# Adapter kernel on one core: norms 1 and 3 on GpSimd, ScalarE's work in another order, the last two tiles stored by SyncE and ScalarE

## The chip, the cores and the metric

One core of a Trainium2 chip runs the whole program. The metric is the device time of one execution in microseconds; less is better.

## The reference

`x` is (64, 32, 512) fp32: 64 sequences of 32 tokens. Two layers, each added to its input:

```python
# layer 0: one 512x512 weight, quantized against a codebook of 64 values
lora_delta = lora_B @ lora_A * 0.5
cb = codebook / clip(max(abs(codebook)), 1e-8)
normalized = (weight + lora_delta) / exp(scale_log)          # scale per row and 128 columns
thresholds = (cb[:-1] + cb[1:]) * 0.5
quantized = cb[searchsorted(thresholds, normalized)]
w = (quantized - normalized) + normalized
x = x + x @ (w * scale + lora_delta).T
# layer 1: each sequence picks one of 16 weights of 512x512
x = x + einsum('bsi,boi->bso', x, weight1[adapter_ids])
```

## The kernel before

Every fp32 product is done as three products of a high and a low part (high·high, low·high, high·low), so a group of matmuls is 3 x 4 = 12.

**Layer 0.** The weight has four row blocks m = 0..3 of 128, the tokens four chunks c = 0..3 of 512 (16 sequences, sorted by adapter; SyncE and ScalarE gather them by 64 KB transfers, `gather`, L276). For each block VectorE makes the norm in PSUM (`normalise`, L755: two operations of 128x512), then picks the quantized value: ScalarE makes 8 masks (`masks_of`, L487) and VectorE does 8 predicated copies (`pick`, L733). In block 0 each pick is preceded by a `hit` (L693) that finds the codebook value of a step in 64 columns. `finish_block` (L767) is four operations and makes the effective weight; ScalarE rounds it to the high part (`w0_high`, L501) and VectorE subtracts for the low part (`w0_low`, L776). GpSimd makes the low parts of the token chunks (`x_low`, L387; for chunks 1 and 3 the high part too), adds the unit matrix to adapters 0 to 3 (`eye`, L394) and sets the start value of each block (`first_q`, L382). TensorE runs 16 groups (m, c) in the order of `L0_ORDER` (L51) at line L879; 14 matmuls on zeros run ahead of them (L911). ScalarE evicts each group (`x1_out`, L505).

**Layer 1.** 23 tiles of 128 tokens, each with one of 16 adapters (in order, 1, 1, 1, 2, 1, 1, 1, 3, 3, 1, 2, 1, 2, 1, 1, 1 tiles). An adapter's 1 MB of weights is loaded into a ring of 8 (`load_w`, L471; adapters 4 to 7 land where the token chunks lay, so each waits for the last group of its chunk), gets the unit matrix added (`eye`, L800, L265), is rounded by ScalarE (`w_high`, L514, L522) and split by VectorE (`w_low`, L804, L269). A tile's rows are split by VectorE in two operations (`split_tile`, L813, lines L822 and L824), multiplied by 12 matmuls (L929), copied out of PSUM by ScalarE (`result`, L524: first the 128 row numbers, L528, then the tile, L529) and scattered by GpSimd's indirect DMA (`store`, L429, L433). VectorE works ahead of TensorE by up to four tiles; `EYE_AFTER` and `LOW_AFTER` (L60, L61) say after which adapter's tiles it prepares which weights.

Each engine works through its own program in the order in which it is written; semaphores tie them together.

Of the kernel before, what the change touches and what calls it, by code (L numbers as in the profile page):

```python
# [8 lines left out]
I32 = mybir.dt.int32  # L9
# [7 lines left out]
B = 64  # L17
# [21 lines left out]
WARM = 14  # L39
PAD_SLOTS = 8  # L40

# [9 lines left out]
L0_ORDER = (("all", 0, 0), ("all", 0, 1), ("all", 1, 0), ("all", 1, 1), ("all", 0, 2), ("all", 1, 2),  # L51
            ("all", 2, 0), ("all", 2, 1), ("all", 2, 2), ("all", 0, 3), ("all", 1, 3), ("all", 2, 3),
            ("all", 3, 0), ("all", 3, 1), ("all", 3, 2), ("all", 3, 3))
# [6 lines left out]
EYE_AFTER = {a: a + 4 for a in range(NA - 4)}  # L60
LOW_AFTER = {a: a + 1 for a in range(3, NA - 1)}  # L61
assert sorted(EYE_AFTER.values()) == sorted(LOW_AFTER.values()) == list(range(FIRST, NA))

def adapter_mlp(nc, x, codebook, ids, w0, scales, lora_a, lora_bt, w1, out):
    ctx = ExitStack()
    with ctx:
# [13 lines left out]
        assert FIRST + CHUNKS == RING and CB * BLK == ROW  # L81

# [56 lines left out]
        end_i = sb("end_i", [1, NA], I32)  # L139
        off_i = sb("off_i", [1, NA], I32)  # L140
# [28 lines left out]
        order_ps = ps_v[0:1, 64:64 + B]  # L169
        count_ps = ps0[0:NA, 2, 0:1]  # L170
# [15 lines left out]

        cmax_ready = sem("cmax_ready")
# [33 lines left out]
        sum_ready = sem("sum_ready")  # L221
        norm_ready = sem("norm_ready")
# [26 lines left out]
        stored = [sem(f"stored{i}") for i in range(YB)]  # L249

# [38 lines left out]

        def count_tiles(eng):  # L290
            return eng.value_load(tiles_i[0:1, 0:1], min_val=B // TB, max_val=MAX_TILES)
# [10 lines left out]
        @block.sync  # L302
        def _(sp):
            sp.dma_start(cbk[:, :], codebook.rearrange("(a n) -> a n", a=1).broadcast_to([P, NC])).then_inc(cb_in, 16)
            sp.dma_start(ids_row[:, :], ids.rearrange("(a n) -> a n", a=1).broadcast_to([B, B])).then_inc(ids_row_in, 16)
            load_scale(sp, 0, 0, 1)
            load_w0(sp, 0, 0, 1)

            sp.wait_ge(cb_in, 16)
            load_scale(sp, 1, 1, 2)  # L310
            load_w0(sp, 1, 1, 2)
            sp.wait_ge(order_ready, 1)
            gather(sp, 0, 0, CB, order_of(sp, 0, 0, CB))
            gather(sp, 1, CB // 2, CB, order_of(sp, 1, CB // 2, CB))
            for c in (2, 3):
                gather(sp, c, 0, CB, order_of(sp, c, 0, CB))

        @block.gpsimd
        def _(pool):
# [77 lines left out]

            pool.wait_ge(last_val_ready, 1)
            first_q(0)
            load_scale(pool, 2, 2, K)  # L400
            load_w0(pool, 2, 2, K)
# [4 lines left out]
            first_q(1)  # L406
            first_q(2)
            g.memset(x1[:, :, B * S:], 0.0)
            delta_one(0)
            first_q(3)  # L410
            x_low(0)
            x_low(1)
            delta_one(1)
            delta_one(2)
            delta_one(3)
            x_low(2)
# [9 lines left out]
            tiles_n = count_tiles(pool)  # L426
# [17 lines left out]
            later_n = pool.value_load(tiles_i[0:1, 1:2], min_val=B // TB - 2, max_val=MAX_TILES - 2)  # L444
# [7 lines left out]
            for h in range(YB):  # L452
                pool.wait_ge(stored[h], (tiles_n + (YB - 1 - h)) // YB * 16)
                pool.sem_inc(y_taken, 1)

        @block.scalar
        def _(act):
# [23 lines left out]
            def delta_out(m):  # L481
                act.wait_ge(delta_ps, m + 1)
                if m == 0:
                    act.wait_ge(sum_ready, 1)
                activation(delta[:, m, :], deltas[m], ACT.Copy, scale=0.5).then_inc(delta_ready, 1)  # L485

            def masks_of(m, begin, end):  # L487
                act.wait_ge(norm_ready, m + 1)
# [25 lines left out]
            def w_high(a):  # L514
                act.wait_ge(eye_ready, a + 1)
                if a == 0:

                    act.wait_ge(norm_ready, K)
# [5 lines left out]
            def result(t1):  # L524
                act.wait_ge(tiles_done, t1 + TILE_BUFS)
                act.wait_ge(y_free, t1)
                at = bass.ds((t1 + (YB - 1)) % YB, 1)
                activation(row_now[:, at], row_i[:, bass.ds(t1 - 1, 1)], ACT.Copy).then_inc(row_ready, 1)  # L528
                activation(y[:, at, :], ps_y[:, at, :], ACT.Copy).then_inc(y_ready, 1)  # L529

            act.wait_ge(order_ps_ready, 1)
            activation(order_i[:, :], order_ps, ACT.Copy, bias=float(B)).then_inc(order_ready, 1)
            act.wait_ge(count_ps_ready, 1)
# [11 lines left out]
            batches = order_of(act, 1, 0, CB // 2)  # L545
# [3 lines left out]
            activation(tiles_i[:, 1:2], end_row_ps[:, NA - 1:NA], ACT.Copy, bias=-2.0)  # L549
# [3 lines left out]
            activation(pos[:, :], pos_ps, ACT.Identity, bias=rank[:, 0:1]).then_inc(pos_ready, 1)  # L553
            act.wait_ge(steps_ready, 1)
            assert KEEP == CB // 2
            for i in range(KEEP):
                masks_of(0, i, i + 1)
                gather(act, 1, i, i + 1, batches[i:i + 1])
            delta_out(0)
            scales_out(1, 1, 2)  # L560
            delta_out(1)
            x_high(0)
            w0_high(0)
            masks_of(1, 0, 2)
            delta_out(2)
            masks_of(1, 2, 4)
            delta_out(3)
            masks_of(1, 4, 6)
            scales_out(2, 2, K)
            masks_of(1, 6, KEEP)  # L570
            x1_out(0, 0)
            load_w(0)
            x1_out(0, 1)
            load_w(1)
# [3 lines left out]
                       bias=row_base[:, 0:1]).then_inc(row_ready, 1)  # L578
            w0_high(1)
            masks_of(2, 0, 1)  # L580
            x_high(2)
            masks_of(2, 1, 4)
            x1_out(1, 0)
            load_w(2)
            masks_of(2, 4, 6)
            x1_out(1, 1)
            load_w(3)
            masks_of(2, 6, KEEP)
            x1_out(0, 2)
            w0_high(2)  # L590
            masks_of(3, 0, 3)
            x1_out(1, 2)
            masks_of(3, 3, 5)
            x1_out(2, 0)
            masks_of(3, 5, KEEP)
            x1_out(2, 1)
            w_high(0)
            x1_out(2, 2)
            w0_high(3)
            w_high(1)  # L600
            x1_out(0, 3)
            w_high(2)
            x1_out(1, 3)
            w_high(3)
            x1_out(2, 3)
# [13 lines left out]
            rows_done(3)  # L619
            last_of_chunk(1)  # L620
            last_of_chunk(2)
            last_of_chunk(3)
            rows_done(MAX_TILES - 3)

            begin = 1
            for a in range(NA):
# [9 lines left out]
                if a in EYE_AFTER:  # L636
                    w_high(EYE_AFTER[a])

        @block.vector
        def _(dve):  # L640
# [31 lines left out]
            link(v.tensor_scalar(cb[:, :], cbk[:, :], cmax[:, 0:1], None, ALU.mult))  # L672
# [20 lines left out]
            def hit(r, to):  # L693
                return v.scalar_tensor_tensor(more_hit[:, r, :], key[:, :], steps[:, r:r + 1], cb[:, :], ALU.is_equal,  # L694
                                              ALU.mult, accum_out=to)

            hit(KEEP - 1, step_cb[:, KEEP - 1:KEEP]).then_inc(last_val_ready, 1)
            steps_n = dve.value_load(n_steps_i[0:1, 0:1], min_val=0, max_val=NC)

            dve.wait_ge(order_ready, 1)  # L700

            def value(i):

                if i < KEEP - 1:
                    r = KEEP - 2 - i
                    hit(r, val[:, r + 1:r + 2]).then_inc(val_ready, 1)
                else:
                    v.tensor_copy(val[:, 0:1], cb[:, NC - 1:NC]).then_inc(val_ready, 1)
# [46 lines left out]
            def normalise(m):  # L755
                dve.wait_ge(delta_ps, m + 1)
                dve.wait_ge(w0_in[min(m, 2)], 16)
                if m >= 1:
# [3 lines left out]
                                       ALU.add).then_inc(sum_ready, 1)  # L762
                dve.wait_ge(inv_ready, min(m + 1, 3))
                dve.wait_ge(sum_ready, m + 1)
                v.tensor_tensor(norms[m], norms[m], inv_scale[:, m, :], ALU.mult).then_inc(norm_ready, 1)  # L765
# [21 lines left out]
            normalise(0)  # L787
            for m in range(K):
                start_block(m)
                pick(m, 0, KEEP)  # L790
                further_steps(m)
                finish_block(m)

                if m < K - 1:
                    normalise(m + 1)
                if m == 0:
                    lists()
                w0_low(m)
# [9 lines left out]
            for a in range(FIRST):  # L808
                w_low(a)

            dve.wait_ge(eye_ready, FIRST)

            def split_tile(t1, off):  # L813
                at = bass.ds((t1 + (TILE_BUFS - 1)) % TILE_BUFS, 1)
                hi = tile_hi[:, at, :].rearrange("p o (k n) -> p (o k) n", k=K)
                lo = tile_lo[:, at, :].rearrange("p o (k n) -> p (o k) n", k=K)
                begin = nc.s_assert_within(t1 * TOK + off - (OFF_BIAS + TOK), 0, PITCH - TOK,
                                           skip_runtime_bounds_check_because="slots of a tile begin before the pad")
                rows = x1[:, :, bass.ds(begin, TOK)]
# [5 lines left out]

            dve.wait_ge(ends_ready, 1)
            begin = 1
            for a in range(NA):
                end = dve.value_load(end_i[0:1, a:a + 1], min_val=1, max_val=MAX_TILES + 1)
# [11 lines left out]
        def _(pe):  # L841
# [13 lines left out]
            def layer0(part, m, c):  # L855
                if part != "low":
# [9 lines left out]
                    elif c == 3:  # L866
                        pe.wait_ge(norm_ready, K)
# [102 lines left out]
```

## Time and profile before

| | us |
|---|---|
| median of 3 runs | 158.91 (158.56 to 159.75) |
| the profiled execution, device time | 160.04 |
| the profiled execution, span of the trace | 158.3 |
| busy: TensorE, VectorE, ScalarE, GpSimd | 131.4, 118.8, 89.2, 76.9 |

The span is the stretch from the first to the last recorded event of one execution; all times of rows are counted from its start. A busy share tells how full an engine was and not whether it set the end: that is read from the chain of waits and from the idle time ahead of single instructions. The granted clock of TensorE is given as a share of 2.4 GHz: 1.00, or 0.50 for 1.2 GHz.

### The profile page before, as it was taken

How to read it: one execution, taken by the hardware profiler on the slowest of the kernel's cores; microseconds unless marked ns; L12 is line 12 of the kernel's file. 1: busy time of each engine (PE TensorE's matmuls, PEld its weight loads, DVE VectorE, ACT ScalarE, POOL GpSimd, SP SyncE). 2: the span in 40 equal slices, each digit the busy share in tenths (PEclk: the TensorE clock that was granted, in tenths of full speed). 3: DMA queues.
4: the chain of work that ended last, by engine and by line, in shares of the span. 5: the costliest groups of instructions: out<-in, count | busy, mean ns of one | idle time of the engine just before them, and what ended most of it. 6: DMA issues, size and time to landing. Idle time of an engine off the chain costs nothing.

```text
span 158.3 us, 2851 instructions
## 1 busy us (share of the span) xinstructions
PE 131.4 (83%) x540; PEld 102.4 (65%) x541; DVE 118.8 (75%) x186; ACT 89.2 (56%) x142; POOL 76.9 (49%) x72
## 2 busy tenths in 40 slices
PE   0199991972899889999999999977999999999910
PEld 0099621750677567778778888755888888788600
DVE  1578989959666889799625589998989989899200
ACT  2246952992784279697131784986236394943110
POOL 7629218992099990000000337745247635579630
PEclk9999997599569999999999999999999999999996
DMA  0957983469839300000299999799738220301211
GB/s 9 244 170 183 336 203 90 126 213 293 266 101 356 151 0 0 0 4 0 48 383 377 385 397 359 232 361 405 260 120 312 102 83 35 133 17 66 83 50 50
DMA packets 14700, 27.71 MB, mean 175 GB/s; under 512 B 2528, under 2 KB 10720, under 8 KB 12640
## 3 DMA queue, kind: packets, MB, share of 16 engines
q10 hardware_dynamic: 3696, 17.57, 30.2%
q1 hardware_dynamic: 8864, 4.77, 10.9%
q0 software_dynamic: 2128, 5.25, 9.3%
q8 instruction: 3, 0.05, 0.1%
q14 instruction: 9, 0.07, 0.1%
HBM read 23.38 MB, written 6.03 MB: 186 GB/s over the span
## 4 chain that ended last, share of the span: by engine, by line
PE 63%; DVE 16%; ACT 7%; issue 6%; DMA 3%; ACTq 1%; POOL 1%; DVEq 0%; SPq 0%; POOLq 0%
PE ps L929 40%; PE ps L879 17%; DVE q L741 5%; PE ps_n L879 4%; ACT x L494 3%; DMA ids_row<-ids 3%; PE ps_w L879 2%; DVE q L769 1%; ACT w_sb L529 1%; DVE upper L682 1%; ACT raw L478 1%; DVE more_hit L694 1%; ACT raw L485 1%; POOL result L433 1%; ACTq L279 1%
## 5 line engine op out<-in xcount | busy, mean ns | idle before, releaser
L929 PE MATMUL ps<-pairs,tile_parts 128*128 x276 | 64.0, 391 | 2.4 <-ACT w_sb L529 1.9
L433 POOL DMA_INDIRECT result<-w_sb,row_now x23 | 37.2, 1615 | 57.2 <-ACT w_sb L529 48.2
L929 PEld LDWEIGHTS ps<-pairs,tile_parts 128*128 128x128 f32 x276 | 51.4, 188 | 14.9 <-issue 4.3
L879 PE MATMUL ps<-pairs,tile_parts 128*128 128x512 f32 x156 | 43.5, 440 | 9.6 <-ACT tile_parts L503 7.9
L879 PEld LDWEIGHTS ps<-pairs,tile_parts 128*128 128x128 f32 x156 | 32.5, 212 | 20.5 <-ACT tile_parts L503 9.2
L269 DVE TENSOR_TENSOR pairs<-raw,pairs 128x2048 fp32r<-128x2048 f32 x16 | 36.3, 2284 | 0.0
L522 ACT ACTIVATE pairs<-raw 128x2048 fp32r<-128x2048 f32 x16 | 30.7, 1916 | 0.0
L741 DVE COPY_PREDICATED q<-x,ps_v 128x512 f32<-128x512 uint16 x32 | 23.7, 742 | 7.1 <-ACT x L494 6.2
L269 POOL TENSOR_TENSOR pairs<-raw,pairs 128x2048 fp32r<-128x2048 f32 x4 | 18.3, 4570 | 11.3 <-ACT pairs L499 11.1
L528 ACT ACTIVATE row_now<-row_i x23 | 4.6, 202 | 27.7 <-PE ps L929 25.4
L824 DVE TENSOR_TENSOR tile_parts<-x,tile_parts x23 | 15.9, 693 | 4.1 <-DVE tile_parts L822 3.3
L822 DVE CAST tile_parts<-x x23 | 9.7, 423 | 5.7 <-issue 3.0
L529 ACT ACTIVATE w_sb<-ps x23 | 13.8, 599 | 0.2 <-issue 0.2
L512 ACT ACTIVATE x<-ps 128x512 f32<-128x512 f32 x13 | 7.9, 606 | 10.6 <-PE ps L879 10.6
L494 ACT ACTIVATE x<-ps_n,neg_steps 128x512 bf16<-128x512 f32 x16 | 10.1, 699 | 1.6 <-DVE ps_n L765 1.6
L265 DVE TENSOR_TENSOR raw<-raw,ident 128x512 f32<-128x512 f32 x12 | 8.2, 685 | 2.7 <-DMA raw<-w_t 2.7
L494 ACT ACTIVATE x<-ps,neg_steps 128x512 bf16<-128x512 f32 x8 | 5.1, 684 | 1.9 <-DVE ps L765 1.8
L879 PE MATMUL ps_n<-pairs,tile_parts 128*128 128x512 f32 x24 | 6.0, 400 | 0.0
L887 PE MATMUL ps_v<-at_slot,i_less 64*1 64x64 f32 x2 | 0.4, 284 | 6.4 <-DVE at_slot L667 6.4
L494 ACT ACTIVATE x<-ps_w,neg_steps 128x512 bf16<-128x512 f32 x8 | 5.2, 715 | 0.8 <-DVE ps_w L765 0.8
L879 PEld LDWEIGHTS ps_n<-pairs,tile_parts 128*128 128x128 f32 x24 | 4.5, 188 | 1.2
L911 PE MATMUL ps<-zeros 128*128 128x512 bf16 x14 | 5.0, 532 | 0.1
(141 smaller groups left out, 100.8 us busy)
## 6 DMA issues: line engine op xcount, KB each, us to landing
raw<-w_t ACTq DMA_DIRECT2D x16, 1024.0 KB, 5.0
raw<-x_t SPq DMA_DIRECT2D x56, 64.0 KB, 2.8
raw<-scales SPq DMA_DIRECT2D x2, 256.0 KB, 5.0
w_sb<-w SPq DMA_DIRECT2D x2, 256.0 KB, 5.4
raw<-scales POOLq DMA_DIRECT2D x1, 512.0 KB, 5.7
w_sb<-w POOLq DMA_DIRECT2D x1, 512.0 KB, 6.8
raw<-x_t ACTq DMA_DIRECT2D x8, 64.0 KB, 4.9
result<-w_sb,row_now POOLq DMA_INDIRECT x23, 4.3
```

The costliest lines, as they stand in the source:

```text
L265: return engine.tensor_tensor(d, d, eye, ALU.add)
L269: return engine.tensor_tensor(lo, landing(s), hi.bitcast(F32), ALU.subtract)
L433: g.indirect_dma_start(rows, bass.IndirectOffsetOnAxis(row_now[:, h:h + 1], 0), y[:, h, :], None, bounds_check=B * S - 1, oob_is_err=False ...
L494: activation(masks[:, n % MASKS, :], norms[m], ACT.Relu, bias=neg_steps[:, r:r + 1]).then_inc(mask_ready, 1)
L512: activation(x1[:, m, c * D:(c + 1) * D], bank(m, c), ACT.Copy).then_inc(x1_ready, 1)
L522: activation(ring_slot(a)[0], landing(a), ACT.Copy).then_inc(w_hi_ready, 1)
L529: activation(y[:, at, :], ps_y[:, at, :], ACT.Copy).then_inc(y_ready, 1)
L741: v.copy_predicated(q[:, m, :], masks[:, n % MASKS, :].bitcast(U16), val[:, r:r + 1].broadcast_to([P, D])).then_inc(picked, 1)
L822: v.tensor_copy(hi, rows).then_inc(tile_hi_ready, 1)
L824: v.tensor_tensor(lo, rows, hi.bitcast(F32), ALU.subtract).then_inc(tile_ready, 1)
L879: last = mm(bank(m, c), w[:, m, k * P:(k + 1) * P], cols[:, :, k, :], start=(n == 0 and k == 0), stop=(n == 2 and k == K - 1))
L929: last = mm(ps_y[:, h, :], xs[:, h, k * P:(k + 1) * P], pairs[:, bass.ds(at + (low + k * D), D)], start=(n == 0 and k == 0), stop=(n == 2 ...
```

## The change

1. `normalise` of blocks 1 and 3 goes to GpSimd: two operations in SBUF on `w0_sb`, and ScalarE copies the result to PSUM (`norm_copy`). Blocks 0 and 2 stay with VectorE.
2. ScalarE copies the scaled codebook to PSUM (`cb_ps`), `hit` reads it there, and the 7 hits and a copy stand together ahead of the picks of block 0 (`values`); the read of the step count is moved behind `normalise(0)`.
3. GpSimd's loads of scales and weights of blocks 2 and 3 (2 x 512 KB) wait until token chunk 0 has landed. ScalarE gathers 12 sequences of chunk 1 and SyncE 4, instead of 8 and 8.
4. ScalarE's order is another one, and `L0_ORDER` puts (3,0), (3,1), (3,2) ahead of (1,3), (2,3). Tiles may be split as soon as their chunk and blocks are there, the first one ahead of the loop; VectorE and ScalarE prepare weights up to adapter 5 ahead of the loop. `w0_low` of blocks 0 and 2 comes after the first pick of the next block.
5. In `result` the tile is copied before its row numbers. The last two tiles are stored by plain conditional DMAs of 32 rows each: 4 + 2 from SyncE, 2 from ScalarE. GpSimd stores the 21 others.

```diff
-L0_ORDER = (... ("all", 2, 2), ("all", 0, 3), ("all", 1, 3), ("all", 2, 3), ("all", 3, 0), ("all", 3, 1), ("all", 3, 2), ("all", 3, 3))
+L0_ORDER = (... ("all", 2, 2), ("all", 0, 3), ("all", 3, 0), ("all", 3, 1), ("all", 3, 2), ("all", 1, 3), ("all", 2, 3), ("all", 3, 3))
-EYE_AFTER = {a: a + 4 for a in range(NA - 4)}
-LOW_AFTER = {a: a + 1 for a in range(3, NA - 1)}
+EYE_AFTER = {0: 6, 3: 7, **{a: a + 4 for a in range(4, NA - 4)}}
+LOW_AFTER = {0: 5, 3: 6, 6: 7, **{a: a + 1 for a in range(7, NA - 1)}}
# SyncE, after the gathers
+            places = [place(sp, tiles_n - 2, j) for j in range(TB)]
+            last_places = [place(sp, tiles_n - 1, j) for j in range(TB // 2)]
+            sp.wait_ge(y_ready, tiles_n + (YB - 1))
+            for j in range(TB):
+                store_place(sp, *places[j], bass.ds(at, 1), j).then_inc(last_stored, 16)
+            sp.wait_ge(y_ready, tiles_n + YB)
+            for j in range(TB // 2):
+                store_place(sp, *last_places[j], bass.ds(last_at, 1), j).then_inc(last_stored, 16)
# GpSimd
+            def normalise(m):
+                pool.wait_ge(w0_in[min(m, 2)], 16)
+                pool.wait_ge(delta_ready, m + 1)
+                g.tensor_tensor(w0_sb[:, m, :], w0_sb[:, m, :], delta[:, m, :], ALU.add).then_inc(pool_sum, 1)
+                pool.wait_ge(inv_ready, min(m + 1, 3))
+                g.tensor_tensor(w0_sb[:, m, :], w0_sb[:, m, :], inv_scale[:, m, :], ALU.mult).then_inc(pool_norm, 1)
             first_q(0)
-            load_scale(pool, 2, 2, K)
-            load_w0(pool, 2, 2, K)
...
+            normalise(1)
+            delta_one(0)
             first_q(2)
+            first_q(3)
+            pool.wait_ge(x_in[0], 16 * CB)
+            load_scale(pool, 2, 2, K)
+            load_w0(pool, 2, 2, K)
             g.memset(x1[:, :, B * S:], 0.0)
             x_low(0)
+            delta_one(1)
             x_low(1)
             delta_one(2)
+            x_low(2)
+            normalise(3)
# ScalarE
-                activation(row_now[:, at], row_i[:, bass.ds(t1 - 1, 1)], ACT.Copy).then_inc(row_ready, 1)
                 activation(y[:, at, :], ps_y[:, at, :], ACT.Copy).then_inc(y_ready, 1)
+                activation(row_now[:, at], row_i[:, bass.ds(t1 - 1, 1)], ACT.Copy).then_inc(row_ready, 1)
+            activation(cb_ps, cb[:, :], ACT.Copy).then_inc(cb_ps_ready, 1)
+            delta_out(0)
             act.wait_ge(steps_ready, 1)
+            masks_and_gather(0, 3)
+            delta_out(1)
             scales_out(1, 1, 2)
+            masks_and_gather(3, KEEP)
             x_high(0)
+            gather(act, 1, KEEP, ACT_SLOTS, batches[KEEP:])
+            norm_copy(1)
             masks_of(1, 0, 2)
             delta_out(2)
+            w0_high(0)
             delta_out(3)
+            masks_of(1, 2, 5)
...
             scales_out(2, 2, K)
             x1_out(0, 0)
             load_w(0)
+            x_high(2)
             w0_high(1)
+            masks_of(2, 0, 4)
# VectorE
             normalise(0)
+            steps_n = values()
             for m in range(K):
                 start_block(m)
+                if m in POOL_NORMS:
+                    pick(m, 0, 1)
+                    if m == 1:
+                        lists()
+                    w0_low(m - 1)
+                    pick(m, 1, KEEP)
+                else:
+                    pick(m, 0, KEEP)
                 further_steps(m)
                 finish_block(m)
+                if m == 1:
+                    normalise(2)
+                    w0_low(1)
+            w0_low(K - 1)
...
+            dve.wait_ge(eye_ready, FIRST)
+            for a in range(FIRST - 1):
+                w_low(a)
+            eye(FIRST)
+            w_low(FIRST - 1)
+            split_rows(1, slice(0, 1), slice(0, TOK))
```

## Rows read from the trace of the kernel before

**Rows 1.** Windows: length; busy us (instructions) of TensorE; granted clock; DMA share; GB/s
```profile
27.00:33.00 6.00, 5.95 (x15) 0.56 0.47 129
33.00:40.00 7.00, 2.58 (x10) 0.93 0.83 277
40.00:46.00 6.00, 5.74 (x14) 0.51 0.64 206
```

**Rows 2.** Chain of work that ended last: start us, us, what
```profile
57.13 10.68 PE ps L879 x44
...
73.49 8.52 PE ps L879 x36
...
84.85 16.32 PE ps L929 x72
...
109.32 38.47 PE ps L929 x168
...
148.12 3.04 PE ps L929 x12
...
152.99 0.97 POOL result L433
```

**Rows 3.** Timeline to the first matmuls: start, us, engine, instruction, idle before it
```profile
11.59 0.70 DVE L761 SCALAR_TENSOR_TENSOR ps<-ps_w,w_sb 128x512 f32<-128x512 f32 x1 [0.69 <-issue]
...
16.08 0.28 DVE L694 SCALAR_TENSOR_TENSOR more_hit<-key,steps,cb 128x64 f32<-128x64 f32 x1
...
18.40 4.97 PE L911 MATMUL ps<-zeros 128*128 128x512 bf16 x14
...
19.54 0.73 DVE L694 SCALAR_TENSOR_TENSOR more_hit<-key,steps,cb 128x64 f32<-128x64 f32 x1
19.58 0.61 POOL L385 COPY q<-step_cb 128x512 f32<-128x512 f32 x1
...
23.48 0.69 DVE L769 TENSOR_TENSOR q<-q,ps 128x512 f32<-128x512 f32 x1 [0.27 <-DVE q L741]
...
26.40 0.60 ACT L503 ACTIVATE tile_parts<-ps 128x512 fp32r<-128x512 f32 x1 [2.28 <-DVE ps L774]
```

**Rows 4.** Timeline of blocks 1 and 2
```profile
28.62 4.80 DVE L741 COPY_PREDICATED q<-x,ps_v 128x512 f32<-128x512 uint16 x6 [0.18 <-ACT x L494]
...
39.61 0.60 ACT L503 ACTIVATE tile_parts<-ps_w 128x512 fp32r<-128x512 f32 x1 [2.31 <-DVE ps_w L774]
40.26 9.91 PEld L879 LDWEIGHTS ps<-pairs,tile_parts 128*128 128x128 f32 x32 [4.21 <-ACT tile_parts L503]
...
55.12 0.60 ACT L503 ACTIVATE tile_parts<-ps_n 128x512 fp32r<-128x512 f32 x1 [2.93 <-DVE ps_n L774]
```

**Rows 5.** Timeline, GpSimd's and ScalarE's operations by size
```profile
22.20 1.91 ACT L499 ACTIVATE pairs<-raw 128x2048 fp32r<-128x2048 f32 x1 [1.59 <-DMA raw<-x_t]
...
30.64 4.58 POOL L269 TENSOR_TENSOR pairs<-raw,pairs 128x2048 fp32r<-128x2048 f32 x1
...
48.13 2.52 POOL L265 TENSOR_TENSOR raw<-raw,ident 128x512 f32<-128x512 f32 x2
```

**Rows 6.** Timeline of VectorE in layer 1, one adapter with one tile
```profile
99.67 0.42 DVE L822 CAST tile_parts<-x  x1
...
101.46 2.28 DVE L269 TENSOR_TENSOR pairs<-raw,pairs 128x2048 fp32r<-128x2048 f32 x1
...
103.66 0.42 DVE L822 CAST tile_parts<-x  x1
```

**Rows 7.** The page's DMA issues: count, KB each, us to landing; then one line's issues, ns
```profile
raw<-w_t ACTq DMA_DIRECT2D x16, 1024.0 KB, 5.0
raw<-x_t SPq DMA_DIRECT2D x56, 64.0 KB, 2.8
...
result<-w_sb,row_now POOLq DMA_INDIRECT x23, 4.3
...
L279 SPq DMA_DIRECT2D raw<-x_t x56: 332/333/1687, 8.4 to 43.5; - x56
```

More of the change, by code:

```diff
@@ L553, in _, with norm_copy, masks_and_gather @@
             activation(pos[:, :], pos_ps, ACT.Identity, bias=rank[:, 0:1]).then_inc(pos_ready, 1)
[L554 to L559 removed]
+            def norm_copy(m):
+                n = POOL_NORMS.index(m) + 1
+                act.wait_ge(pool_norm, n)
+                act.wait_ge(sum_dve, n)
+                activation(norms[m], w0_sb[:, m, :], ACT.Copy).then_inc(norm_act, 1)
+            def masks_and_gather(begin, end):
+                for i in range(begin, end):
+                    masks_of(0, i, i + 1)
+                    gather(act, 1, i, i + 1, batches[i:i + 1])
+            delta_out(0)
+            act.wait_ge(steps_ready, 1)
+            masks_and_gather(0, 3)
+            delta_out(1)
             scales_out(1, 1, 2)
[L561 removed]
+            masks_and_gather(3, KEEP)
             x_high(0)
[L563 removed]
+            gather(act, 1, KEEP, ACT_SLOTS, batches[KEEP:])
+            norm_copy(1)
             masks_of(1, 0, 2)
             delta_out(2)
[L566 removed]
+            w0_high(0)
             delta_out(3)
[L568 to L574, printed above, removed]
+            masks_of(1, 2, 5)
             act.wait_ge(lists_ready, 1)
@@ L617, in _ @@
             last_of_chunk(0)
-            rows_done(3)
+            rows_done(1)
+            w_high(3)
             last_of_chunk(1)
             last_of_chunk(2)
+            w_high(4)
+            x1_out(1, 3)
+            rows_done(1)
+            w_high(5)
+            x1_out(2, 3)
+            rows_done(1)
             last_of_chunk(3)
             rows_done(MAX_TILES - 3)
+            act.wait_ge(row_ready, 1)
+            tiles_n = count_tiles(act)
+            last_places = [place(act, tiles_n - 1, j) for j in range(TB // 2, TB)]
+            last_at = nc.snap((tiles_n + (YB - 1)) % YB, engines=[act.engine])
             begin = 1
@@ L637, in _ @@
                     w_high(EYE_AFTER[a])
+            for j in range(TB // 2, TB):
+                act.wait_ge(y_ready, tiles_n + YB)
+                store_place(act, *last_places[j - TB // 2], bass.ds(last_at, 1), j).then_inc(act_stored, 16)
+            act.wait_ge(act_stored, 8 * TB)
+            act.sem_inc(all_stored, 1)
         @block.vector
@@ L806, in w_low, with split_rows @@
                 split_low(v, a).then_inc(w_ready, 1)
[L808 to L814, printed above, removed]
+            def split_rows(t1, at, begin):
                 hi = tile_hi[:, at, :].rearrange("p o (k n) -> p (o k) n", k=K)
                 lo = tile_lo[:, at, :].rearrange("p o (k n) -> p (o k) n", k=K)
-                begin = nc.s_assert_within(t1 * TOK + off - (OFF_BIAS + TOK), 0, PITCH - TOK,
-                                           skip_runtime_bounds_check_because="slots of a tile begin before the pad")
-                rows = x1[:, :, bass.ds(begin, TOK)]
+                rows = x1[:, :, begin]
                 dve.wait_ge(tiles_done, t1)
@@ L824, in split_tile @@
                 v.tensor_tensor(lo, rows, hi.bitcast(F32), ALU.subtract).then_inc(tile_ready, 1)
-            dve.wait_ge(ends_ready, 1)
-            begin = 1
+            def split_tile(t1, off):
+                begin = nc.s_assert_within(t1 * TOK + off - (OFF_BIAS + TOK), 0, PITCH - TOK,
+                                           skip_runtime_bounds_check_because="slots of a tile begin before the pad")
+                split_rows(t1, bass.ds((t1 + (TILE_BUFS - 1)) % TILE_BUFS, 1), bass.ds(begin, TOK))
+            dve.wait_ge(eye_ready, FIRST)
[4 more added lines that the diff above has]
+            split_rows(1, slice(0, 1), slice(0, TOK))
+            dve.wait_ge(ends_ready, 1)
+            link(v.tensor_scalar(split_end_i[:, :], end_i[:, :], 2.0, None, ALU.max))
+            for a in range(FIRST + 1, MADE):
+                eye(a)
+            w_low(FIRST)
+            begin = 2
             for a in range(NA):
-                end = dve.value_load(end_i[0:1, a:a + 1], min_val=1, max_val=MAX_TILES + 1)
+                end = dve.value_load(split_end_i[0:1, a:a + 1], min_val=2, max_val=MAX_TILES + 1)
                 off = dve.value_load(off_i[0:1, a:a + 1], min_val=0, max_val=OFF_BIAS)
```

142 lines of the change are left out of this document (83 added, 59 removed).

## The prediction

> **What bounds the kernel now.** I read the chain of waits first. From 57.1 us on it is TensorE almost without a break: the rest of layer 0 up to 84.85, layer 1 up to 151.16 (148.12 + 3.04), then one store [rows 2]. A matmul of layer 0 takes 0.237 us there (8.52 / 36), one of layer 1 0.227 to 0.229 (16.32 / 72, 38.47 / 168) [rows 2]. Layer 0 has 16 x 12 = 192 matmuls, layer 1 23 x 12 = 276. So layer 0 needs 45.5 us at full clock but lasts from about 27.0 to 84.85, 57.8 us: some 12 us are lost in it, and it starts late. Layer 1 needs 9 tiles at 2.72 and 14 at 2.75, 62.9 us, and takes 66.3 (151.16 - 84.85): 3.4 us are lost. The tail, from the last matmul to the end of the span, is 158.3 - 151.16 = 7.1 us.
>
> Next, where layer 0 loses it. The timeline shows that TensorE has to wait for each block's effective weight: VectorE's finish of block 0 begins at 23.48 and the rounding that releases TensorE comes at 26.40 [rows 3]; the next two come at 39.61 and 55.12 [rows 4]. So a block costs 13.2 and 15.5 us, while a block's four groups need only 11.4 us (48 x 0.237) at full clock. The windows add that after each pause of nearly 4 us the clock is down: 0.56 in 27 to 33 and 0.51 in 40 to 46 [rows 1], where only 15 and 14 matmuls were done in 6 us instead of 25. Up to 57 us the chain belongs to VectorE (picks and finish), with ScalarE's masks between.
>
> Layer 1's loss is VectorE's: for an adapter with one tile it repeats a split of two operations, one unit matrix and one 2.28 us weight split, every 3.99 us (99.67 to 103.66) [rows 6], against TensorE's 2.72 a tile.
>
> **The change, part by part.**
>
> *Start.* `normalise(0)` waits 0.69 us for the read of the step count [rows 3]; that read now comes after it: -0.65. The hits cost 0.28 us alone, but 0.73 while GpSimd copies in SBUF [rows 3]; with the accumulator's read I take 0.38 a hit, so seven and a copy 2.9, then eight picks at 0.77 (six took 4.80, the first 0.74 long) [rows 4]. From norm 0 at 12.5: hits end at 15.5, picks at 21.7, finish from 22.0 instead of 23.48, effective weight 24.9 instead of 26.4. If reading PSUM makes a hit dearer, its bound is the 0.73: 7 x 0.35 = 2.5 us more; if nothing collides any more, 0.3 us less. I take the low side, as GpSimd's neighbours are the only cause that the rows show. The row's collision is what the Trainium skill (SBUF — State Buffer, "SBUF: two separate sides") calls an exclusive lock between GpSimd and a VectorE operation with two SBUF inputs; by it each hit is free of GpSimd, as by the row. ScalarE's `cb_ps` copy delays its small startup work by 0.25 us, covered by TensorE's LoRA products.
>
> *Block 1.* Its norm is made while block 0 is picked. GpSimd pays 2 x 1.26 us (two unit-matrix additions of the same 128x512 took 2.52) [rows 5], from about 15, so ready near 18; ScalarE's copy costs 0.6 and comes after the high part of chunk 0. VectorE saves the two operations, 1.4 us, on the path. The Trainium skill (GPSIMD Engine Reference, "Engine selection") advises VectorE for such work, as GpSimd is about twice slower with two inputs; the rows agree (1.26 against 0.70), but here the 2.5 us lie under the picks. What covers them has some 4 us to spare. Block 1 then is: first pick 0.8, list 0.2, low part of block 0 0.7, seven picks 5.4, finish 3.2 = 10.3 us: 24.9 to 35.2, before 39.6.
>
> *Block 2* keeps its norm on VectorE: 1.4 + low part 0.7 + picks 6.2 + finish 3.2 = 11.5: 46.7, before 55.1. *Block 3*: 10.2, so 56.9. In sum block 2's weight comes 8.4 us earlier.
>
> *What must not be late for this.* ScalarE: masks of block 1, `scales_out(2)` (2.2), one eviction, high part of chunk 2 (1.91) end near 34.5, 0.7 before the weight of block 1. Chunk 0 landed at 22.2 [rows 5], held up by the 1 MB that GpSimd loaded meanwhile; without it I estimate 19.5 (16 issues at 0.51 from 8.4, plus the 2.8 to landing [rows 7]). The moved 1 MB is issued near 20 to 21 and is there by 28; it is needed at 30. GpSimd: low part of chunk 0 (4.58 as the row of chunk 1 [rows 5]) to 26.4, cast and low part of chunk 1 to 33.3, chunk 2 to 39.1, norm 3 to 41.6, low part of chunk 3 to about 51: each ahead of its group. So group (0,1) ends at 34.3 and TensorE starts (1,0) at 35.8 instead of 40.26.
>
> *TensorE in layer 0.* 48 matmuls lie between 35.8 and the weight of block 2: at full clock they end at 47.2, with a fallen clock at 50.0 (2.8 more, 14 matmuls at half rate as in 40 to 46 [rows 1]). The pauses ahead of it are now 1.5 to 2.5 us instead of nearly 4, so I take the middle, 48.6. From there 120 matmuls without a wait, 28.4 us: layer 0 ends at 77.0. That is 7.85 earlier.
>
> *Layer 1.* The adapters 4, 5, 6 load after (3,0), (3,1), (3,2), now 14, 11 and 8 us ahead of layer 1's start, and VectorE, free of layer 0 at 58, prepares adapters 0 to 5 before TensorE arrives. By VectorE's own times (3.99 an adapter, 1.4 a further tile) the second tile is ready near 80.5, TensorE wants it at 79.75: 0.7 lost; after that it stays 1 to 4 tiles ahead, by the end only 0.5 us. So 62.9 + 0.7 = 63.6 instead of 66.3: -2.7. Layer 1 ends at 140.6.
>
> *Tail.* The tile is copied 0.15 us earlier; then, instead of one 0.97 us descriptor write begun 1.83 after the last matmul and a landing of about 4.3 [rows 2, 7], two plain stores each on SyncE and ScalarE. Nearest row: a 64 KB issue, 0.33 alone, 0.5 with its registers, and 2.8 to landing [rows 7]. Eviction 0.9, second issue begun 0.7 later, landing 2.8 to 4.3: 4.4 to 5.9; middle 5.2. SyncE has to issue four stores for the tile before, 2.8 us at 0.7, which just fits the 2.75 of a tile. -1.9.
>
> **Sum.** 7.85 + 2.7 + 1.9 = 12.5 us off the span of 158.3: 145.8. The profiled execution was measured at 160.04 and the median is 158.91; taking 12.5 off the median gives 146.4.
>
> **Rivals.**
> - *The tail gains nothing* (0.15): a store from SyncE with its condition takes 1.2 us, so four for the tile before it push the last two back. For: no row has a conditional issue, and one gather took 1.69 [rows 7]. Against: the median 0.33. 148.3.
> - *Layer 1 stays bound by VectorE* (0.17): if block 3 ends late or `w_high` waits behind ScalarE's evictions, layer 1 takes 66.3 again instead of 63.6. For: the 0.5 us to spare at its end are thin. Against: VectorE starts on it 9 us earlier. 146.4 + 2.7 = 149.1.
> - *The order on ScalarE bites* (0.1): x chunk 2 or the moved scales land 2 us later than taken; `w0_high(1)` stands behind both, all later blocks move by 2, and the clock falls as well (1.4): 149.8.
> - *All goes well* (0.1): no fall of the clock (-1.4), tail at its low bound (-0.8): 144.2.
> - *Slower* (0.03): TensorE stays at the lower level. At 1.2 GHz a matmul takes 0.43 us (14 in 6), 0.19 more; from 66 additional ones the 12.5 us are eaten, and 144 of layer 0's would cost 27: 173. For: TensorE now arrives at half done data with many short waits. Against: both falls of the clock followed a pause of nearly 4 us and were over some 6 us later [rows 1].
> - *My forecast* (0.45).
>
> **How the numbers follow.** The forecast's own bounds are the clock (+-1.4), the tail (+-0.8) and hits (up to +2.5): 144 to 149. The range to 150 takes in all rivals but the slow one, from 143.5 for a tail and a start both better. A difference of about 1% (1.6 us) is what a measurement can tell. Every case but one is over 5% faster; a sum of several mishaps to no change gets 0.02: faster 0.95, same 0.02, slower 0.03.
>
> **What would show it.** Roundings of blocks 0 to 2 at 24.9, 35.2 and 46.7 (each right if within 1 us); hits at 0.28 to 0.3 each; norm 1 on GpSimd ended by 19; the first matmul of (1,0) near 35.8; the last of layer 0 at 77; layer 1 in 63 to 64; last matmul to end of span 5.2. The prediction is wrong in its kind if TensorE still pauses for VectorE's block weights by more than now, if the clock is at 0.5 for more than 12 us, or if layer 1 still takes 66.

## The result and the profile after

The changed kernel takes 153.18 us in the median (153.03 to 154.34, 4 runs) against 159.33 for the kernel before on the same chips: a ratio of 0.964 (95% interval 0.958 to 0.969), 6.15 us off. The forecast was 12.5 us off, 146.4, with a range of 143.5 to 150.0: right in its direction, and twice too large. Executions of a kernel over 1.5% above its fastest are left out of the ratios, and of the medians below.

The profiled executions are the long ones of their kernels, 160.04 us before and 154.34 after (the others after: 153.03 to 153.68), so this table compares like with like. That of the changed kernel has a mean granted clock of 0.955; its others lie between 0.955 and 0.977, which matters in experiment 1.

| us | before | after | forecast |
|---|---|---|---|
| span of the profiled execution | 158.3 | 152.5 | 145.8 |
| end of layer 0 | 84.85 | 82.79 | 77.0 |
| layer 1 | 66.3 | 66.0 | 63.6 |
| last matmul to end of span | 7.1 | 3.7 | 5.2 |

The chain of waits of the changed kernel: start, length, what. L984 are the matmuls of layer 0, L1034 those of layer 1, L564 the rounding of a block's weight, L590 the copy of a result; "issue" is time for which the profile shows no releaser.

```profile
46.48 0.61 ACT tile_parts L564
47.09 1.73 issue
48.82 25.45 PE ps L984 x96
74.27 2.84 PE ps_w L984 x12
77.11 5.68 PE ps_n L984 x24
...
85.51 8.49 PE ps L1034 x36
94.00 0.57 issue
94.57 11.47 PE ps L1034 x48
106.22 0.61 ACT w_sb L590
107.02 38.41 PE ps L1034 x168
145.72 3.04 PE ps L1034 x12
```

These rows answer to [rows 2]. Block 2's weight comes when forecast (rounding at 46.48; forecast 46.7, before 55.12 [rows 4]). But 132 matmuls of layer 0 still follow 48.82, not 120 from 48.6, and the first 96 take 25.45 us instead of 22.7. In layer 1 there are pauses at 94.0, 106.0 and 145.4 as there were before.

The timeline of ScalarE and TensorE shows why 132 are left (idle time before the instruction, and its releaser, meaning what ended that idle time, in brackets; L573 is the eviction of a group, L560 the high part of a token chunk, L555 the masks):

```profile
33.57 1.91 ACT L560 ACTIVATE pairs<-raw 128x2048 fp32r<-128x2048 f32 x1 [2.98 <-DMA raw<-x_t]
...
34.29 11.08 PE L984 MATMUL ps<-pairs,tile_parts 128*128 128x512 f32 x40 [1.42 <-POOL pairs L285]
35.39 0.58 ACT L564 ACTIVATE tile_parts<-ps_w 128x512 fp32r<-128x512 f32 x1
...
43.88 1.26 ACT L555 ACTIVATE x<-ps_n,neg_steps 128x512 bf16<-128x512 f32 x2
...
46.48 0.60 ACT L564 ACTIVATE tile_parts<-ps_n 128x512 fp32r<-128x512 f32 x1 [1.34 <-DVE ps_n L863]
46.97 1.26 ACT L555 ACTIVATE x<-ps_n,neg_steps 128x512 bf16<-128x512 f32 x2
...
48.11 0.61 ACT L573 ACTIVATE x<-ps 128x512 f32<-128x512 f32 x1
...
48.82 25.45 PE L984 MATMUL ps<-pairs,tile_parts 128*128 128x512 f32 x96 [3.44 <-issue]
```

TensorE finishes group (0,2) at 45.4 (34.29 + 11.08; 4 matmuls of (0,1), then 36 of (1,0), (1,1), (0,2)). The next group, (1,2), goes into the same bank of PSUM (where TensorE's results accumulate), so (0,2) has to be evicted first. ScalarE is idle from 45.1, but in its order the rounding of block 2 stands first, and that waits for VectorE until 46.48; two masks follow, then the eviction at 48.11. TensorE waits 3.44 us and resumes 0.1 us behind the eviction's end. "issue" as the releaser is no explanation here: the semaphore is counted up by ScalarE's eviction, as the times and the code show.

The windows of TensorE (length; busy us, instructions; granted clock; DMA share; GB/s) show what the pause brings with it. They answer to [rows 1]:

```profile
32.00:34.00 2.00, 0.88 (x3) 0.50 0.81 216
34.00:36.00 2.00, 1.71 (x4) 0.50 0.55 148
...
44.00:46.00 2.00, 1.38 (x6) 1.00 1.06 411
46.00:48.00 2.00, 0.00 (x0) 0.89 0.60 242
48.00:50.00 2.00, 1.18 (x3) 0.50 0.02 8
50.00:52.00 2.00, 2.00 (x7) 0.50 0.00 0
52.00:54.00 2.00, 2.00 (x6) 0.50 0.00 0
54.00:56.00 2.00, 2.00 (x9) 0.90 0.00 0
```

At 0.50, 1.2 GHz, TensorE works on 11 matmuls in the 4 us from 50 to 54; at 1.00, from 56 to 60, on 19.

### The profile page after: what moved, and what is told of

The parts are those of the page before. It is cut to its first block, busy times and chain, and to the rows that moved or that the text cites. A ratio compares the mean times of both kernels' runs of the same rounds, so it can differ in the third digit from the quotient of the medians.

```text
span 152.5 us, 2895 instructions
## 1 busy us (share of the span) xinstructions
PE 132.4 (87%) x540; PEld 102.3 (67%) x541; DVE 114.6 (75%) x183; ACT 89.3 (59%) x146; POOL 77.2 (51%) x74
## 4 chain that ended last, share of the span: by engine, by line
PE 65%; SPq 12%; issue 7%; DVE 7%; DMA 5%; ACT 2%; ACTq 0%; DVEq 0%
PE ps L1034 42%; PE ps L984 17%; SPq L295 10%; DVE q L830 4%; PE ps_n L984 4%; DMA raw<-x_t 3%; DMA ids_row<-ids 3%; PE ps_w L984 2%; SPq L288 2%; ACT tile_parts L564 1%; DVE ps_n L863 0%; DVE ps_n L861 0%; DVE ps_n L859 0%; DVE q L858 0%; ACT w_sb L590 0%
## 5 line engine op out<-in xcount | busy, mean ns | idle before, releaser
L1034 PE MATMUL ps<-pairs,tile_parts 128*128 x276 | 64.3, 392 | 1.8 <-ACT w_sb L590 1.0
L494 POOL DMA_INDIRECT result<-w_sb,row_now x21 | 32.4, 1542 | 59.0 <-issue 41.9
L1034 PEld LDWEIGHTS ps<-pairs,tile_parts 128*128 128x128 f32 x276 | 51.4, 188 | 14.6 <-issue 4.1
L984 PE MATMUL ps<-pairs,tile_parts 128*128 128x512 f32 x156 | 43.0, 439 | 7.3 <-issue 3.4
L984 PEld LDWEIGHTS ps<-pairs,tile_parts 128*128 128x128 f32 x156 | 32.3, 211 | 18.4 <-issue 6.5
L590 ACT ACTIVATE w_sb<-ps x23 | 13.8, 598 | 31.8 <-PE ps L1034 26.9
L584 ACT ACTIVATE pairs<-raw 128x2048 fp32r<-128x2048 f32 x16 | 30.6, 1914 | 2.3 <-DVE raw L281 1.2
L830 DVE COPY_PREDICATED q<-x,ps_v 128x512 f32<-128x512 uint16 x32 | 23.6, 739 | 4.9 <-ACT x L555 4.0
L912 DVE TENSOR_TENSOR tile_parts<-x,tile_parts (+1 forms) x23 | 15.9, 693 | 3.4 <-DVE tile_parts L910 2.5
L910 DVE CAST tile_parts<-x (+1 forms) x23 | 9.9, 430 | 6.8 <-PE ps L1034 4.4
L573 ACT ACTIVATE x<-ps 128x512 f32<-128x512 f32 x13 | 7.9, 610 | 10.8 <-PE ps L984 10.8
L555 ACT ACTIVATE x<-ps_n,neg_steps 128x512 bf16<-128x512 f32 x16 | 9.9, 705 | 0.0
L1016 PE MATMUL ps<-zeros 128*128 128x512 bf16 x14 | 6.1, 626 | 0.0
L560 ACT ACTIVATE pairs<-raw 128x2048 fp32r<-128x2048 f32 x2 | 3.8, 1910 | 3.7 <-DMA raw<-x_t 3.7
L984 PE MATMUL ps_n<-pairs,tile_parts 128*128 128x512 f32 x24 | 5.8, 400 | 0.0
L984 PEld LDWEIGHTS ps_n<-pairs,tile_parts 128*128 128x128 f32 x24 | 4.5, 188 | 1.2
L555 ACT ACTIVATE x<-ps_w,neg_steps 128x512 bf16<-128x512 f32 x8 | 5.0, 727 | 0.0
L281 POOL TENSOR_TENSOR raw<-raw,ident 128x512 f32<-128x512 f32 x4 | 5.0, 1287 | 0.0
```

The source lines that it names most:

```text
L281: return engine.tensor_tensor(d, d, eye, ALU.add)
L494: g.indirect_dma_start(rows, bass.IndirectOffsetOnAxis(row_now[:, h:h + 1], 0), y[:, h, :], None, bounds_check=B * S - 1, oob_is_err=False ...
L555: activation(masks[:, n % MASKS, :], norms[m], ACT.Relu, bias=neg_steps[:, r:r + 1]).then_inc(mask_ready, 1)
L584: activation(ring_slot(a)[0], landing(a), ACT.Copy).then_inc(w_hi_ready, 1)
L830: v.copy_predicated(q[:, m, :], masks[:, n % MASKS, :].bitcast(U16), val[:, r:r + 1].broadcast_to([P, D])).then_inc(picked, 1)
L910: v.tensor_copy(hi, rows).then_inc(tile_hi_ready, 1)
```

## The experiments

The ratios are against the kernel before, run beside each kernel on the same chip; medians of different groups of runs are compared by their ratios.

**1. The eviction moved up.**

```diff
             masks_of(3, 0, 2)
+            x1_out(0, 2)
             w0_high(2)
             masks_of(3, 2, 4)
-            x1_out(0, 2)
```

> The changed kernel with one line moved: ScalarE evicts group (0,2) ahead of the rounding of block 2's weight, not behind it. Theory A (an eviction stood behind a wait on ScalarE): TensorE's pause from 45.4 to 48.8 shrinks to 0.6 us, the clock does not fall to 0.50 after it, layer 0 ends near 77.3 instead of 82.8, and the kernel takes 147.5 to 149.5. Theory B (block 2's weight is what TensorE waits for): layer 0 ends under 1 us earlier. Theory C (layer 1 is bound by the preparation of weights on ScalarE and VectorE): layer 0 ends 5 us earlier, but layer 1 takes 2 to 4 us longer, and the kernel is at 150 to 152.

Measured: 149.39 us, ratio 0.939 (0.934 to 0.943). The chain of this kernel:

```profile
35.95 9.83 PE ps L984 x36
45.78 0.73 issue
46.51 22.96 PE ps L984 x96
...
77.99 11.21 PE ps L1034 x48
```

The pause is 0.73 us, the same 96 matmuls take 22.96 instead of 25.45 us, and the clock stays at 1.00:

```profile
46.00:48.00 2.00, 1.49 (x6) 1.00 0.63 266
48.00:50.00 2.00, 2.00 (x10) 1.00 0.00 0
```

Layer 0 ends at 77.99. That is theory A: 4.8 us between these two executions, of which 2.3 are the time at which TensorE resumes (48.82 to 46.51) and 2.5 the clock that fell in the pause. The medians give less, 3.8 us (153.18 to 149.39; 4.0 by the ratios), as the profiled execution of the changed kernel is 0.7 to 1.3 us longer than its others. Layer 1 takes 65.9 us (66.0 in the changed kernel), so theory C, that it would give the time back, falls too: its own loss stays what it was.

**2 and 3. ScalarE's reading of the last places**, alone and with the eviction. In the changed kernel ScalarE does no work for 4.4 us at the start of layer 1, while it reads the places of the last tile into registers, and the first result is copied 2.3 us after its tile is done.

```diff
             last_of_chunk(1)
+            act.wait_ge(row_ready, 1)
+            tiles_n = count_tiles(act)
+            last_places = [place(act, tiles_n - 1, j) for j in range(TB // 2, TB)]
+            last_at = nc.snap((tiles_n + (YB - 1)) % YB, engines=[act.engine])
             last_of_chunk(2)
...                           # the same four lines are taken out ahead of ScalarE's loop of layer 1
```

> The changed kernel with ScalarE's reading of the last tile's places moved from the start of layer 1 to behind the eviction of group (3,1). Theory A (ScalarE's 4.4 us pause at the start of layer 1 lies beside VectorE's work and costs nothing): 152.7 to 153.5, as the changed kernel. Theory C (the pause delays results, loads and roundings by 2.3 us and so makes the pauses of TensorE in layer 1): layer 1 shorter by 1 to 2 us, 151 to 152.

> Both moves. If the pause on ScalarE does not count: as the first kernel, 147.5 to 149.5. If layer 1 is bound by ScalarE's readiness once layer 0 ends earlier: 1 to 2 us below the first kernel.

Measured: 152.48 (ratio 0.959, 0.953 to 0.965) and 150.26 (0.945, 0.938 to 0.951). Both intervals overlap those of the kernels without the move, so the reading costs nothing that can be measured: layer 1 takes 65.6 us in both, 0.3 to 0.4 less than without the move, where theory C wanted 1 to 2. The big gap on ScalarE is no cause of the pauses.

The profile of the second kernel also shows the wait of experiment 1 once more, in another size: first its chain, then TensorE's timeline.

```profile
47.16 0.61 ACT tile_parts L564
47.77 1.73 issue
```

```profile
49.50 10.89 PE L984 MATMUL ps<-pairs,tile_parts 128*128 128x512 f32 x45 [2.12 <-issue]
```

The eviction stands behind the rounding as in the changed kernel, but group (0,2) ended later here (47.4), so TensorE waits 2.12 us and not 3.44, and the clock stays at 1.00: the 96 matmuls behind take 22.96 us. Layer 0 ends at 80.98, and at 78.95 in the third kernel, which has the eviction moved: 2.0 us (medians 2.2). So the eviction is worth 2 to 4 us, and the clock does not fall there in every execution.

For layer 1 the chain of the third kernel, through 84 to 103 us, names a cause:

```profile
91.39 0.43 DVE tile_parts L910
...
92.17 0.31 DVEq L934
92.52 0.20 DVEq L934
...
92.81 0.58 DVEq L935
93.42 0.19 DVEq L935
```

**4. The rounding of block 1 moved up as well.** It was ready at 33.2 but stood behind the high part of chunk 2, which waited for its transfer until 33.57 (timeline above), and ran at 35.39.

```diff
             load_w(0)
+            w0_high(1)
             x_high(2)
-            w0_high(1)
```

> The first kernel with also the high part of token chunk 2 put behind the rounding of block 1's weight, which it held back by 2.1 us (weight ready 33.2, rounding 35.4). If block 1's rounding is on the path by way of VectorE (its low part, then block 2's picks): block 2's weight 1.4 us earlier and 1 to 1.5 us off the first kernel. If TensorE is held by its own 48 matmuls after group (0,1), which ends at 35.6 in any case: within 0.5 us of the first kernel.

Measured: 149.04, ratio 0.937 (0.932 to 0.943), so no difference to the first. The rounding is 2.1 us earlier (33.22), but TensorE does 40 matmuls from 34.28 as before and has its next wait at the eviction of (0,2): the low part of chunk 1 and its own 40 matmuls set the pace, not block 1's weight. That hangs on when chunk 2 lands: TensorE waited for block 1's rounding 0.19 us in experiment 1, but 1.75 us in experiment 2, where the high part of chunk 2 began at 34.31 and the rounding at 36.12. The edit takes this wait away; the medians don't show it as a gain.

**5. The tail alone**, on the kernel before: the stores of SyncE and ScalarE, GpSimd's loop shorter by two tiles, and

```diff
+                activation(y[:, at, :], ps_y[:, at, :], ACT.Copy).then_inc(y_ready, 1)
                 activation(row_now[:, at], row_i[:, bass.ds(t1 - 1, 1)], ACT.Copy).then_inc(row_ready, 1)
-                activation(y[:, at, :], ps_y[:, at, :], ACT.Copy).then_inc(y_ready, 1)
```

> The kernel before with part 5 alone: tile copied ahead of its row numbers, the last two tiles stored by SyncE and ScalarE. From the changed kernel's tail (3.7 us from the last matmul to the end of the span, against 7.1) this part alone is worth 3.4 us: 155.6 to 156.2. If ScalarE's reading of the places at the start of layer 1 (4.4 us without work) costs something there, 156.5 to 158.

Measured: 156.46, ratio 0.984 (0.980 to 0.987), 2.3 us off and between the two expected ranges. In its profile, the longest of its five executions (157.53 us), the time from the last matmul to the end of the span is 3.8 us (152.0 to 155.8) against 7.1, and layer 1 takes 66.3 as before; but block 0's rounding comes at 27.18 instead of 26.40 [rows 3], so 0.8 us are lost ahead of it. Whether that belongs to the edit or to this execution was not tried.

**6. Register reads ahead of layer 1.** A first test of theory D (VectorE's sequencer, the part that reads registers and branches, is what makes TensorE pause), on the kernel of experiment 1:

```diff
             for a in range(FIRST - 1):
                 w_low(a)
+            early = [(value_load(split_end_i[a]), value_load(off_i[a])) for a in range(7)]   # in short
             eye(FIRST)
```

> The kernel with the eviction moved (149.39), in which VectorE reads ends and offsets of adapters 0 to 6 into registers ahead of layer 1, where it waits for adapter 4's weights. Theory D (VectorE's sequencer: for each adapter two register reads, a branch and address work of about 1.7 us, bare wherever no weight split lies over them, is what makes TensorE pause in layer 1, which takes 65.9 us in place of 62.9): layer 1 in 63.5 to 64.5, the kernel 1.5 to 2.5 us faster, 147 to 148. Rival (the pauses come from TensorE's own register reads every four tiles, or from ScalarE): within 0.4 us of 149.4.

Measured: 153.53 (153.46 to 154.61), ratio 0.969 (0.965 to 0.973): 4 to 5 us slower than with the eviction alone. The timeline of VectorE, from an execution of 156.11 us, says where:

```profile
67.21 0.16 DVE L924 TENSOR_SCALAR split_end_i<-end_i 1x16 int32<-1x16 int32 x1
76.08 0.69 DVE L281 TENSOR_TENSOR raw<-raw,ident 128x512 f32<-128x512 f32 x1 [8.71 <-issue]
```

14 reads in 8.71 us, 0.62 each, stood ahead of adapter 4's unit matrix, which could have run at 69.4 (experiment 1). The expectation put them into a wait of 3.65 us without multiplying 14 by their length. The miss tells two things: the price of a read, and that VectorE is on the path at the start of layer 1.

**7. The same reads under the weight splits.** VectorE's sequencer goes on while the datapath works (this run shows it), so two reads lie under each of the first two splits of 2.28 us, and ten under the third and the wait.

```diff
-            for a in range(FIRST - 1):
-                w_low(a)
+            w_low(0)
+            early = [place_of(0)]          # place_of: the two reads for an adapter
+            w_low(1)
+            early += [place_of(1)]
+            w_low(2)
+            early += [place_of(a) for a in range(2, 7)]
             eye(FIRST)
             w_low(FIRST - 1)
```

> As the kernel with the reads ahead of layer 1, but with those 14 reads (0.62 us each there, 8.7 us in a row, which made adapter 4's unit matrix 6.7 us late) laid under VectorE's first three weight splits and its 3.65 us wait for adapter 4: 2, 2 and 10 of them. Theory D (register reads not covered by a weight split are what makes TensorE pause in layer 1): splits of adapters 5 and 6 follow 1.8 to 2.1 us after the one before instead of 2.7 to 3.3, layer 1 takes 63.5 to 65 instead of 65.9, the kernel 147.5 to 148.6 against 149.4 with the eviction moved. Rival (other causes): layer 1 in 65.5 to 66.2 and the kernel within 0.4 us of 149.4.

Measured: 147.41, ratio 0.925 (0.921 to 0.929), clearly under experiment 1 (0.934 to 0.943). Layer 1 in the chain:

```profile
78.48 2.72 PE ps L1042 x12
81.22 60.36 PE ps L1042 x264
```

It ends at 141.58: 63.1 us instead of 65.9, and the 264 matmuls run without one pause. (The kernel gained 2.0 us and not 2.8, as layer 0 ended 0.5 later in this execution.) VectorE's splits (first operation, L910) of adapters 4 to 6, first here, then in the changed kernel:

```profile
88.42 0.42 DVE L910 CAST tile_parts<-x  x1
...
90.20 0.42 DVE L910 CAST tile_parts<-x  x1
...
92.21 0.43 DVE L910 CAST tile_parts<-x  x1
```

```profile
95.28 0.42 DVE L910 CAST tile_parts<-x  x1
...
98.47 0.43 DVE L910 CAST tile_parts<-x  x1 [1.32 <-PE ps L1034]
...
101.24 0.54 DVE L910 CAST tile_parts<-x  x1 [0.89 <-PE ps L1034]
```

1.8 and 2.0 us apart instead of 3.2 and 2.8. The releaser shown in the changed kernel, TensorE, had been done for over 7 us (the split at 101.24 is the eighth and needs only the end of the fourth tile, at 94.0): idle time of the sequencer was put down to a semaphore that was long there. Theory D holds. Its rivals were TensorE's own register reads, every four tiles, and ScalarE: neither engine's program was touched here, and the pauses are gone.

**8. Norms 1 and 3 back on VectorE**, in the kernel of experiment 1.

```diff
             start_block(m)            # ahead of it, for m in (1, 3):
+                    normalise(m)      # VectorE
-            normalise(1)              # GpSimd, and normalise(3)
-            norm_copy(1)              # ScalarE, and norm_copy(3)
```

ScalarE's order changes with it, as VectorE's norms need: the roundings of blocks 0 and 2 come ahead of the next block's masks. So the run prices the norms together with this order.

> The kernel with the eviction moved, with norms 1 and 3 made by VectorE again (two operations each) and ScalarE's two copies gone; ScalarE rounds the weights of blocks 0 and 2 ahead of the next block's masks, as the order needs then. If the norms lie on the path: blocks 1 and 2 1.4 to 2 us later, layer 0 ends 1.5 to 3 us later, 151 to 152.5. If token chunk 2 and TensorE's own groups hide them: under 0.7 us, 149.2 to 150.1.

Measured: 150.19, ratio 0.946 (0.942 to 0.949), 0.8 us slower, between what was expected with the norms on the path and off it; layer 0 ends 0.9 us later (78.91). Block 1's rounding comes at 35.46 (35.32 with GpSimd's norms), block 2's at 47.44 instead of 46.40. So 1.0 us of the saved 1.4 reaches block 2, and nothing of it block 1, whose rounding stood behind chunk 2 in experiment 1. At one end the interval just touches that of experiment 1.

**9. GpSimd's 1 MB loaded early again**, in the kernel of experiment 1.

```diff
             first_q(0)
+            load_scale(pool, 2, 2, K)
+            load_w0(pool, 2, 2, K)
...
-            pool.wait_ge(x_in[0], 16 * CB)
-            load_scale(pool, 2, 2, K)
-            load_w0(pool, 2, 2, K)
```

> The kernel with the eviction moved, with GpSimd's 1 MB of scales and weights loaded early again, ahead of token chunk 0. If the late load matters: token chunk 0 lands at 22 instead of 19.1, the copy of norm 1, its masks and the rounding of block 0 follow 1 to 3 us later, 150.5 to 152. If not: within 0.7 us of 149.4.

Measured: 151.7, ratio 0.953 (0.949 to 0.958), 2.3 us slower; layer 0 ends at 80.42 instead of 77.99. ScalarE's timeline:

```profile
22.96 1.91 ACT L559 ACTIVATE pairs<-raw 128x2048 fp32r<-128x2048 f32 x1 [4.11 <-DMA raw<-x_t]
...
25.10 0.60 ACT L622 ACTIVATE ps_w<-w_sb 128x512 f32<-128x512 f32 x1 [0.23 <-issue]
...
27.37 0.61 ACT L563 ACTIVATE tile_parts<-ps 128x512 fp32r<-128x512 f32 x1
```

Chunk 0 lands at 22.9 instead of 19.1, and block 0's rounding, 23.6 in experiment 1, waits behind the high part, the norm's copy and the masks until 27.4.

**10. The hits with the codebook in SBUF**, in the kernel of experiment 1.

```diff
-    return v.scalar_tensor_tensor(more_hit[:, r, :], key[:, :], steps[:, r:r + 1], cb_ps, ALU.is_equal,
+    return v.scalar_tensor_tensor(more_hit[:, r, :], key[:, :], steps[:, r:r + 1], cb[:, :], ALU.is_equal,
```

> The kernel with the eviction moved, with the hits reading the codebook from SBUF again (ScalarE's copy to PSUM stays, unused). If GpSimd's copies and sums collide with them: hits of 0.28 become 0.45 to 0.73 beside GpSimd's work of 12.3 to 13.8 us, block 0 is 0.5 to 1.5 us later, and the kernel 0 to 1.5 us slower than 149.4, as token chunk 1 gates group (0,1) in any case. If nothing collides: no difference, and hits of 0.28.

Measured: 149.39, ratio 0.943 (0.938 to 0.948): no difference.

```profile
12.25 0.60 POOL L434 COPY q<-step_cb 128x512 f32<-128x512 f32 x1
12.31 0.62 DVE L785 SCALAR_TENSOR_TENSOR more_hit<-key,steps,cb 128x64 f32<-128x64 f32 x1 [0.26 <-issue]
...
12.87 0.27 DVE L785 SCALAR_TENSOR_TENSOR more_hit<-key,steps,cb 128x64 f32<-128x64 f32 x1
```

One hit of seven still collides with a copy of GpSimd's, for 0.34 us; GpSimd is idle for the rest (12.85 to 14.6). What took the collisions away is that the hits stand together, not that they read PSUM.

**11. All three edits together** (experiments 1, 4 and 7).

> The three edits together: eviction of (0,2) and rounding of block 1 moved up on ScalarE, VectorE's 14 register reads laid under its weight splits. By the sum of single effects (149.04 with the first two, 0.8 to 2 for the reads): 147.0 to 148.3, the fastest of all; if the reads do nothing, 149.0.

Measured: 146.63 (146.17 to 146.92), ratio 0.921 (0.919 to 0.924), the lowest median of all and 0.4 us below what was expected. Its interval overlaps that of experiment 7, so a gain from experiment 4's edit is still not shown.

## Why the prediction was wrong, and where it was right

Against the sum of 12.5 the profile shows 5.8: layer 0 ended 5.8 us later than forecast, layer 1 took 2.4 us longer, and the tail was 1.5 us better.

- **The start: right in kind, 1.4 us better than forecast.** Block 0's rounding came at 23.48 (forecast 24.9 within 1 us, before 26.40 [rows 3]). The seven hits are 0.20 us apart, not 0.38, as each accumulator read lies under the next hit.
- **Blocks 1 and 2: right in time.** Roundings at 35.39 and 46.48 (forecast 35.2 and 46.7), block 1 by luck: VectorE was ready at 33.2, and chunk 2 landed at 33.5, so the high part ahead of the rounding ended at 35.4 and not at 34.5. In this execution nothing hung on it (experiment 4). The rival "the order on ScalarE bites" named the right kind of fault at this place, where it cost nothing.
- **"48 matmuls lie between 35.8 and the weight of block 2": the step that failed.** Only 36 could run. The last 12, group (1,2), need the eviction of (0,2), and the new order had put that behind the very rounding whose time I had just worked out. I listed what ScalarE must do ahead of each rounding, but not what waits behind one. It cost 3.8 us by the medians (experiment 1), 4.8 in the profiled execution: 2.3 in the pause and 2.5 as the clock fell. The forecast clock cost of 2.8 for a fall was close; that a fall could come after a pause at 45.4 was not seen, and ahead of 35.8 there was one too (windows with 0.50 from 32 to 36). With the eviction moved layer 0 still ends 1.0 us later than forecast, of which 0.73 is the wait for the eviction itself, which no term held.
- **Layer 1: the term was mis-sized, by 2.4 us.** "VectorE's own times (3.99 an adapter, 1.4 a further tile)" was read from stretches in which each adapter had a weight split [rows 6]. The change takes the splits of adapters 5 and 6 ahead, and with them the cover of two reads and a branch, so adapters without a split cost 2.8 to 3.2 us and, with the reads covered, 1.8 to 2.0. Layer 1 then takes 63.1 (experiment 7); the forecast 63.6 holds for that kernel. The rival "layer 1 stays bound by VectorE" had 0.17 and came true, for another reason than those it gave.
- **Two of the three signs of being wrong in kind came.** Layer 1 took 66.0. The mean clock of 0.955 over 152.5 us means about 13.7 us at 0.50 (an estimate, 0.045 x 152.5 / 0.5; 16.8 before, from 0.947), more than the 12 named, a bound that the kernel before did not keep either. The third, longer pauses for VectorE's block weights, did not: the pause of 3.44 us was for an eviction.
- **The tail: right in kind, under-sized.** 3.7 us against 5.2. The two stores of ScalarE take 0.89 us to issue after 149.93, and the span ends 1.7 us after the last of them was issued; I had taken 0.7 a store and 2.8 to 4.3 for landing. Alone, on the kernel before, the part was worth 2.3 us (experiment 5).
- **The moved loads: right.** Chunk 0 landed at 19.1 (forecast 19.5, before 22.2 [rows 5]), and that is worth 2.3 us, the largest single edit that was undone. That sum stood in none of the terms by itself.
- **GpSimd's norms: right in price, small in worth.** They took 1.27 us an operation, as in [rows 5], and were over by 17.4. Undone, together with ScalarE's order that belongs to them, they cost 0.8 us.
- **The hits in PSUM: worth nothing here.** The rule of the Trainium skill (SBUF — State Buffer, "SBUF: two separate sides") that the prediction drew on agrees with the one collision of experiment 10 (0.62 us instead of 0.28, beside a copy of GpSimd's); but it was a rule on a cost that the new order had removed anyway.

## What to carry to other kernels

In an engine with its own fixed order, each wait has two sides: what it needs, and what stands behind it. Before moving a wait up, go through the operations behind it and ask which other engine needs each of them before the wait is over; here one eviction behind one rounding cost about 4 us of the 12.5 expected. And where a loop's period is read from a trace, ask which part of it was covered by another: here two register reads and a branch under a 2.3 us operation cost nothing, and set the period once that operation was taken out.

## What was not expected of the hardware

- A read of a register from SBUF and its follow-ups take 0.62 us of an engine's sequencer (14 in 8.71 us), as much as a 128x512 copy on ScalarE (0.60), and lie under the datapath's work where that is long enough: 10 of them between a split of 2.28 us and the end of a wait of 3.9 us delayed what follows by 0.2 us at most (adapter 4's unit matrix came 0.7 us later than in experiment 1, and its load was issued 0.5 later).
- The profile names TensorE as the releaser of splits that waited for the sequencer itself, with the tile in question ended over 7 us earlier. Only the chain of waits showed the reads.
- A pause of 3.44 us took 2.5 us more with it through the granted clock, so it cost 1.7 times its length in that execution; pauses of 0.73 (experiment 1) and 2.12 us (experiment 2) at the same place took nothing. One fall came in each of the three between 30 and 42 us as well, where pauses of 1.4 to 2.4 us stand.
